# A rescale ahead of the exponentials, and norm work behind a clip, in a fused attention and expert kernel

**Profiler page.** One profiled execution on the slowest core, in us unless ns is written; L12 is line 12 of the kernel. 1 busy time (PEld: TensorE's weight loads), 2 busy tenths in 40 slices (PEclk: granted clock), 3 DMA queues, 4 the chain that ended last, 5 costly groups with the idle time before them and its releaser, 6 DMA issues.

```text
span 2257.8 us, 31362 instructions
## 1 busy us (share of the span) xinstructions
PE 1867.8 (83%) x8882; PEld 1520.2 (67%) x8882; DVE 1397.3 (62%) x2549; ACT 977.9 (43%) x1643; POOL 1003.6 (44%) x1124
## 2 busy tenths in 40 slices
PE   5646799898888989988898998899899677999860
PEld 5214577777777777777777777777778576887640
DVE  2424476777667677766767676677677567323446
ACT  0023456445545544554554455446455342333220
POOL 0101454356445734644573564457357431234434
PEclk9757899999989989999998999899999655999985
DMA  4476522222321322232132223213222642456877
GB/s 134 146 251 212 149 84 75 87 73 85 128 75 57 128 88 72 83 130 75 57 128 88 73 79 134 75 57 112 81 74 102 202 158 76 155 166 209 273 256 246
DMA packets 135353, 278.34 MB, mean 123 GB/s; under 512 B 20584, under 2 KB 43752, under 8 KB 134888
## 3 DMA queue, kind: packets, MB, share of 16 engines
q1 hardware_dynamic: 112912, 215.51, 28.2%
q0 software_dynamic: 22240, 60.44, 8.9%
HBM read 209.12 MB, written 66.79 MB: 122 GB/s over the span
## 4 chain that ended last, share of the span: by engine, by line
PE 49%; DVE 18%; issue 12%; ACT 9%; DMA 6%; SPq 3%; POOL 2%; DVEq 1%; ACTq 1%; POOLq 0%
PE ps L890 13%; PE ps L892 11%; PE ps L891 11%; ACT arena L711 4%; DVE small L1348 4%; PE ps L968 3%; ACT arena L746 3%; DVE arena L1354 2%; PE ps L1002 2%; DVE work L1382 2%; PE ps L1186 2%; DMA work<-pair_d,small 1%; DVE turning L1324 1%; ACT ps L754 1%; DMA work<-h_d,small 1%
## 5 line engine op out<-in xcount | busy, mean ns | idle before, releaser
L890 PE MATMUL ps<-arena 128*128 128x512 f32 (+1 forms) x1280 | 506.1, 395 | 127.2 <-ACT ps L754 81.1
L891 PE MATMUL ps<-arena 128*128 128x512 f32 (+1 forms) x1280 | 486.7, 380 | 0.0
L892 PE MATMUL ps<-arena 128*128 128x512 f32 (+1 forms) x1280 | 485.5, 379 | 0.0
L746 ACT ACTIVATE arena<-small 128x512 fp32r<-128x512 f32 x320 | 201.6, 630 | 564.5 <-DVE small L1348 564.5
L551 POOL TENSOR_TENSOR arena<-small,arena 128x512 fp32r<-128x512 f32 x192 | 250.3, 1304 | 434.6 <-ACT small L748 434.4
L890 PEld LDWEIGHTS ps<-arena 128*128 128x128 f32 x1280 | 249.6, 195 | 207.2 <-ACT ps L754 99.9
L1348 DVE SCALAR_TENSOR_TENSOR small<-ps,con 128x512 f32<-128x512 f32 x320 | 218.8, 684 | 113.7 <-PE ps L968 110.6
L892 PEld LDWEIGHTS ps<-arena 128*128 128x128 f32 x1280 | 249.1, 195 | 45.8
L891 PEld LDWEIGHTS ps<-arena 128*128 128x128 f32 x1280 | 250.9, 196 | 35.9
L711 ACT ACTIVATE arena<-ps 128x512 fp32r<-128x512 f32 (+1 forms) x304 | 174.5, 577 | 151.8 <-PE ps L892 111.6
L968 PE MATMUL ps<-arena 128*128 128x512 f32 (+1 forms) x768 | 214.6, 361 | 0.0
(11 more groups left out here) (235 smaller groups left out, 3521.5 us busy)
## 6 DMA issues: line engine op xcount, KB each, us to landing
arena<-head_o SPq DMA_DIRECT2D x64, 1024.0 KB, 4.8
hw<-head_w SPq DMA_DIRECT2D x64, 512.0 KB, 3.6
pair_d<-small SPq DMA_DIRECT2D x78, 256.0 KB, 2.3
work<-in_x SPq DMA_DIRECT2D x8, 1024.0 KB, 6.9
head_o<-arena SPq DMA_DIRECT2D x16, 512.0 KB, 3.0
work<-in_x POOLq DMA_DIRECT2D x8, 1024.0 KB, 6.3
table_d<-zeros SPq DMA_DIRECT2D x4, 2048.0 KB, 16.5
x_d<-work SPq DMA_DIRECT2D x8, 1024.0 KB, 4.6
```

The lines of the kernel that those rows point to most:

```text
L746: act.activation(prob[:, g, 0, :], clipped[:, g, :], ACT.Exp, scale=SCALE).then_inc(s["e_hi"], 1)
L890: pe.matmul(o, wgt(0), act_(0), start=first, stop=False, skip_group_check=held)
L891: pe.matmul(o, wgt(1), act_(0), start=False, stop=False, skip_group_check=held)
L892: return pe.matmul(o, wgt(0), act_(1), start=False, stop=last, skip_group_check=held)
```

**Timings so far.**

- median of 3 runs: 2258.96 us (2258.85 to 2263.22)
- the profiled execution: 2259.43 us
- its span: 2257.8 us
- TensorE (PE) busy: 1867.8 us, 83%
- VectorE (DVE) busy: 1397.3 us, 62%
- ScalarE (ACT) busy: 977.9 us, 43%
- GpSimd (POOL) busy: 1003.6 us, 44%
- mean granted TensorE clock: 0.894

**Reference program.**

```python
scores = jnp.einsum('bhqd,bhkd->bhqk', q, k)
scores = jnp.clip(scores, -80.0, 80.0)
scores = jnp.where(causal[None, None], scores, -jnp.inf)
weights = jax.nn.softmax(scores / jnp.sqrt(jnp.float32(d_qk)), axis=-1)
attn = jnp.einsum('bhqk,bhkd->bhqd', weights, v)
out = attn.transpose(0, 2, 1, 3).reshape(B, S, H * D_H) @ W_O.T
...
x = x + ga * attention(h)
h = _layernorm(x, axis=-1) * (1 + cb) + sb
```

**Patch.** In ScalarE's program the rescale of the third tile (index 2) of the pair before is called ahead of the exponentials of group 3, where it was called behind them. In VectorE's program the first piece of norm or residual work of a pair is called behind the clip of group 2, where it was called ahead of the remainder of group 1 and that clip. No instruction is added or removed.

```diff
@@ ScalarE, batch
                     if follows:
                         high_query(pair + 1, 0, u)
                         high_rope(pair + 1, u)
-                    exps(pair, 3)
                     if p > 0:
                         rescale(pair - 1, u, 2)
+                    exps(pair, 3)
                     high_attn(pair, 0)
                     if p > 0:
                         rescale(pair - 1, u, 3)
@@ VectorE, batch
                     if follows:
                         rotate(ahead, 1)
-                    aside(b, p, 0, first, last)
                     if tokens:
                         low_token(b + 1, 0)
                     low_prob(pair, 1)
                     clip(pair, u, 2)
+                    aside(b, p, 0, first, last)
                     if tokens:
                         low_token(b + 1, 1)
                     if p > 0:
```

**Effect.** Change in run time: -3.2%.

| | time, us | ratio to before, 95% interval |
|---|---|---|
| before (4 runs) | 2259.32 median (2258.85 to 2263.22) | |
| changed (4 runs) | 2186.41 median (2182.58 to 2191.96) | 0.9676 [0.9649, 0.9702] |

The changed kernel is 73 us faster. The span of its profiled execution is 2182.0 us, against 2257.8.

A forecast was written before the change was run, and what follows sets the result against it. TensorE was taken to bind the attention loop, held up by a chain through VectorE and ScalarE. Waits of 81 us, 50 us of clock and 40 us of clip, overlapping, gave a ceiling near 130; 40%, 54 us, gave 2205 us, range 2165 to 2247.

The forecast's parts named there:

- the product waits for a rescale behind two exponentials: TensorE's product into the third tile waits for ScalarE's rescale behind group 3's exponentials; moved ahead, product about 2 us earlier.
- Part of it came back as other waits: Of a ceiling near 130 us, much was to return as waits for the fourth tile's rescale and for VectorE.
- clip 2 could come only about 1.1 us earlier: VectorE's clip of group 2, with norm work moved behind it, was bound by its scores too; about 1.1 us winnable.
- The sum: 81 us of waits, 50 us of slow clock, 40 us of earlier clip, mostly the same time; 54 us taken.
- the norm work's 40 us: VectorE's clip 2 about 1 us earlier in 5 pairs of 8 batches, mostly the same time as the other terms.
- The 40%: Share taken of the ceiling near 130 us over the attention loop, giving 54 us.
- The 2.44 us of one wait: TensorE's idle time ahead of one product into the third tile; at that length 81 us meant some 33 waits.
- The clock: Waits of TensorE lower its granted clock, 0.67 around one; an estimated 1.5 us per wait, another 50 us.
- The way to a slower kernel: Norm work behind the clip delays sums' inverses and query remainder: 0.5 us in 56 pairs, 2287 us; chance of slower 0.08.

**Why the time came out, and why the prediction was only partly right.**

**The main cause.** The change made the kernel 73 us faster (2259.32 to 2186.41 us) because the norm and residual work no longer stands ahead of VectorE's remainder of group 1 and clip of group 2. With that edit alone, the rescale left where it was, the kernel took 2180.51 us, and a batch 186.91 us, the same as with both (186.89), against 197.79 before. Of the two operations that it moves forward the trace points to the clip: TensorE's idle time put on VectorE's remainders of probabilities was only 5.5 us before. Clip 2 starts a chain that goes through ScalarE's exponentials, its query copy, VectorE's query remainder, clip 3, the next exponentials and the rescale to TensorE's product. Its start came 1.5 to 3.9 us earlier in each of the five pairs that had such work, and the work found room behind the clip, where VectorE had waited for ScalarE.

**That the product waits for a rescale behind two exponentials, and that moving the rescale ahead of them wins most of the time: the wait was seen rightly, its worth was not.** This step failed. With the rescale moved alone the kernel took 2254.52 us, 0.997 of before [0.9947, 0.9992], though TensorE's idle time put on the rescale fell from 81.1 to 39.1 us. A releaser in a profile is the last link of a chain: moving the work at its head cut the same wait to 25.1 us without touching the rescale. Part of it came back as other waits, as the prediction had said: TensorE's waits for VectorE's scaled sums rose from 8.5 to 21.4 us. More than half of what the rescale's move could win was taken by GpSimd's load. With GpSimd's table stores and three of four Newton steps left out, the same move brought 32 us (2241.80 to 2209.85 us). With both in place VectorE's busy time rose by 4.0 us a batch, one remainder from 0.68 to 3.60 us, and TensorE's waits for a sum of GpSimd's from 6.0 to 13.1 us; which of the two weighs more was not tested. The Trainium skill, SBUF — State Buffer, section Who interferes with whom, says that a VectorE instruction with two SBUF inputs contends with a GpSimd instruction that reads SBUF; this trace agrees, with the 0.68 and 3.60 us of one instruction with two SBUF inputs, while the clip, which reads PSUM and one SBUF tensor, took 684 ns in the mean in both kernels.

**That clip 2 could come only about 1.1 us earlier, being bound by its scores: wrong, by a misread row.** The prediction set scores that start at 1101.20 in the kernel before against the clip at 1102.96. Those scores were group 3's. The rows of the kernel before, around that place:

```profile
1098.48 0.61 PE L968 MATMUL ps<-arena 128*128 128x512 f32 x2
...
1098.94 0.95 PE L1002 MATMUL ps<-con,turning 128*128 128x1 f32 x8
1099.10 0.37 DVE L1409 BATCH_NORM_AGGREGATE mv<-st 128x2 f32<-128x6 f32 x4
...
1099.75 0.48 PE L890 MATMUL ps<-arena,hw 128*128 128x512 f32 x1
...
1100.90 1.09 DVE L1318 TENSOR_SCALAR nr<-nr 128x4 int32<-128x4 int32 x1 [0.16 <-DVE nr L1317]
...
1102.36 0.68 DVE L1354 TENSOR_TENSOR arena<-small,arena 128x512 fp32r<-128x512 f32 x1
```

TensorE's program has group 2's scores, then the sums' columns (L1002), then a query (the row with `hw`), then group 3's scores. So the scores for this clip ended at 1099.09, and the clip waited 3.87 us behind them, 3.26 us of which is the norm block from 1099.10 to 1102.36. The changed kernel at that pair of another batch:

```profile
866.01 0.61 PE L968 MATMUL ps<-arena 128*128 128x512 f32 x2
...
866.62 1.37 DVE L1354 TENSOR_TENSOR arena<-small,arena 128x512 fp32r<-128x512 f32 x1
...
867.92 0.68 DVE L1348 SCALAR_TENSOR_TENSOR small<-ps,con 128x512 f32<-128x512 f32 x1
```

Here the clip starts 1.30 us behind the end of its scores. With the work of this pair and the one before it put back ahead of the clip the kernel took 2211.25 us, against 2186.41: 25 us for two pairs of each batch, which the prediction had at about 1 us each, 16 us.

**The sum.** 54 us were forecast and 73 measured, so the time lay in the range, but the terms were the wrong way round. 81 us of waits for the rescale and 50 us of slow clock were to be had from its move, and the norm work's 40 us were mostly counted as the same time. Measured alone, the first brought 6.5 us and the second 80. The 40% that was taken of the whole was worked out from nothing. That the overrated and the underrated term met in the range is luck. The 2.44 us of one wait was also not typical: the 81.1 us are 43 waits, 1.9 us in the mean, and not 33.

**The clock.** An estimated 50 us were to be had from it. The same matmuls took 20.1 us less (1867.8 to 1847.7, mean granted clock 0.894 to 0.901), and none of it came with the rescale's move alone (1867.8 us), but with the norm work's alone 27.1 us did (1840.7). That more idle time goes with a lower clock shows the other way too: in the kernel where the rescales stood behind ScalarE's attention and query copies the idle time of the products rose by 27 us, the matmuls took 57 us more at a granted clock of 0.869, and the kernel took 2349.38 us.

**The way to a slower kernel.** Norm work behind the clip was to delay the sums' inverses, and ScalarE in the rescale. In one pair of the changed kernel it does: a rescale waits 0.60 us for the ratio of the sums. In all, ScalarE's rescales waited 5.2 us for it, where it was 1.4. The chain through clip 2 outweighs that by far.

**What to carry to other kernels.**

When a wait is put down to one instruction, follow the chain back to where an engine still has work of no urgency ahead of an urgent one, and move that; moving the last link may gain little. Before calling an instruction bound by its input, count its groups in the producer's program order, since rows with one line number can belong to different groups. An operation that starts earlier on one engine can lose its gain where operations of VectorE and GpSimd on SBUF come to overlap: compare VectorE's busy time, not only the idle times.

**What was not expected of the hardware.**

One VectorE remainder of 128x512 took 3.60 us instead of 0.68 when it met a GpSimd sum (1.92 us) and a GpSimd remainder (1.55 us) in a row. It ended 0.56 us after the second of them, about as if it had stood still until both were done. In the changed kernel this happened at the same place of six batches, with 3.46 to 3.65 us each time. VectorE's normalisation of one tile with one SBUF tensor input took 1.61 us beside GpSimd and 0.54 us alone, in the same pair of the changed kernel. The rows:

```profile
871.24 1.61 DVE L1436 TENSOR_SCALAR work<-work,mvx,rstdx 128x512 f32<-128x512 f32 x1
871.26 1.31 POOL L551 TENSOR_TENSOR arena<-small,arena 128x512 fp32r<-128x512 f32 x1
...
873.65 0.54 DVE L1436 TENSOR_SCALAR work<-work,mvx,rstdx 128x512 f32<-128x512 f32 x1
```

And putting one short ScalarE rescale behind two more copies of some 0.6 us and the next behind one, in each pair, cost 88 us, of which 57 us were slower matmuls and not idle time.
